# A two-layer graph kernel: products ahead of the first load, one fold moved to VectorE, two loads moved, the last row's norm reordered, the last block's norm halved

**Profiler page.** How to read it: one execution, slowest core, us unless ns; L and a number is a source line. 1 busy time by engine, 2 the same in 40 slices (tenths; PEclk the granted TensorE clock), 3 DMA queues, 4 the chain that set the end, 5 groups by cost and what they waited for, 6 DMA issues and landing times.

```text
span 584.8 us, 5197 instructions
## 1 busy us (share of the span) xinstructions
PE 562.9 (96%) x1742; PEld 321.4 (55%) x1742; DVE 480.1 (82%) x539; ACT 511.8 (88%) x542; POOL 90.2 (15%) x78
## 2 busy tenths in 40 slices
PE   6999999898999999999999999999999999986996
PEld 5888888464655555555555555555555555533442
DVE  4767777997879898988988898989898989758952
ACT  3778888699987998999799979997999799889894
POOL 1799999600000000000000000000000000000000
PEclk9999999999999999999999999999999999998999
DMA  4891000598788888888878779887888874464012
GB/s 168 321 418 54 20 1 0 180 392 326 285 298 301 314 305 310 306 298 304 313 299 314 298 284 324 303 335 279 329 308 304 292 291 160 165 241 143 1 54 90
DMA packets 22986, 142.25 MB, mean 243 GB/s; under 512 B 2704, under 2 KB 2864, under 8 KB 6576
## 3 DMA queue, kind: packets, MB, share of 16 engines
q1 hardware_dynamic: 22672, 141.65, 64.8%
q10 hardware_dynamic: 288, 0.27, 0.2%
HBM read 139.81 MB, written 2.10 MB: 243 GB/s over the span
## 4 chain that ended last, share of the span: by engine, by line
PE 83%; ACT 9%; DVE 5%; issue 2%; DMA 1%; ACTq 0%; DVEq 0%
PE l_ps L374 32%; PE acc_ps L341 16%; PE hw_ps L310 5%; PE hw_ps L312 5%; PE hw_ps L311 5%; PE acc_ps L334 4%; PE acc_ps L332 4%; PE acc_ps L333 4%; ACT wt L465 2%; DVE wt L596 2%; ACT wt L470 2%; ACT wt L482 1%; ACT wt L475 1%; PE acc_ps L288 1%; DVE wt L602 1%
## 5 line engine op out<-in xcount | busy, mean ns | idle before, releaser
L374 PE MATMUL l_ps<-wt,msg 128*128 128x512 f32 x512 | 231.2, 595 | 4.4 <-DVE msg L633 4.4
L374 PEld LDWEIGHTS l_ps<-wt,msg 128*128 128x128 f32 x512 | 97.1, 191 | 117.2 <-issue 110.4
L596 DVE SCALAR_TENSOR_TENSOR wt<-wt 128x2048 f32<-128x2048 f32 x64 | 148.2, 2315 | 0.0
L465 ACT ACTIVATE wt<-wt 128x2048 f32<-128x2048 f32 x64 | 121.5, 1898 | 7.7 <-DVE wt L596 7.6
L470 ACT ACTIVATE wt<-wt 128x2048 f32<-128x2048 f32 x64 | 122.4, 1913 | 2.0
L341 PE MATMUL acc_ps<-row_in,x 128*128 128x512 f32 x264 | 118.3, 592 | 0.0
L482 ACT ACTIVATE wt<-wt 128x2048 f32<-128x2048 f32 x39 | 74.1, 1901 | 26.3 <-DVE wt L602 26.3
L602 DVE SCALAR_TENSOR_TENSOR wt<-wt 128x2048 f32<-128x2048 f32 x39 | 89.1, 2284 | 8.5 <-ACT wt L470 8.5
L452 ACT ACTIVATE prods<-hw_ps,node 128x128 f32<-128x128 f32 x256 | 73.1, 372 | 20.1 <-PE hw_ps L312 18.6
L341 PEld LDWEIGHTS acc_ps<-row_in,x 128*128 128x128 f32 x264 | 50.1, 190 | 61.6 <-issue 61.2
L569 DVE SCALAR_TENSOR_TENSOR part_acc<-hw_ps,node,part_acc 128x128 f32<-128x128 f32 x224 | 60.8, 343 | 21.1 <-PE hw_ps L312 21.1
(11 more groups left out here) (64 smaller groups left out, 382.5 us busy)
## 6 DMA issues: line engine op xcount, KB each, us to landing
row_in<-adjT_dram SPq DMA_DIRECT2D x64, 1024.0 KB, 6.7
wt<-adjT_dram SPq DMA_DIRECT2D x64, 1024.0 KB, 4.8
x_in<-xT_dram SPq DMA_DIRECT2D x8, 256.0 KB, 3.5
x_row<-xT_dram SPq DMA_DIRECT2D x8, 256.0 KB, 5.9
outT_dram<-sumT SPq DMA_DIRECT2D x8, 256.0 KB, 2.0
W_in<-W_dram SPq DMA_DIRECT2D x3, 256.0 KB, 4.7
W_in<-W_dram ACTq DMA_DIRECT2D x1, 256.0 KB, 3.7
B_sb<-B_dram SPq DMA_DIRECT2D x1, 256.0 KB, 4.9
```

Of the source, the lines that this page charges most:

```text
L374: mm = pe.matmul(l1_ps[:, t % L1_BANKS, :], msg[:, c % 2, k, :], wt[t % WT_RING][:, k, :], start=(k == 0), stop=(k == CH - 1))
L465: act.activation(w[:, :, :], w[:, :, :], ACT.Ln, bias=TINY).then_inc(ln_made, 1)
L596: dve.scalar_tensor_tensor(out=w, in0=w, scalar=1.0, in1=w, op0=ALU.is_lt, op1=ALU.mult).then_inc(mask_made, 1)
```

**Timings so far.**

| | before |
|---|---|
| median of 3 runs | 587.53 us (587.17 to 588.13) |
| profiled execution, time | 586.65 us |
| profiled execution, span | 584.8 us |
| PE busy | 562.9 us (96%) |
| ACT busy | 511.8 us (88%) |
| DVE busy | 480.1 us (82%) |
| POOL busy | 90.2 us (15%) |

**Computes.**

```python
# layer 0
node = x @ W1                                    # 16 factors per node
hw   = einsum('nc,kcf->nkf', x, W2)
x0   = einsum('nk,nkf->nf', node, hw)
x1   = layernorm(x + relu(adj @ x0 + node @ b))
# layer 1
msg  = x1 @ W + B
sens = exp(-(1.0 / adj - 1.0) ** 2 / (2.0 * 0.5 * 0.5))
out  = layernorm(x1 + where(adj < 1.0, sens, 0.0) @ msg)
```

**Modification.** Eight products of a constant tile run on TensorE before anything is loaded, W1 is loaded ahead of the first part of W2, and the first products are ordered so that the remainders are needed later. The second half of the last block's fold goes from GpSimd to VectorE, behind the first mask. The two late weight slots are loaded in steps 6 and 10, not 3 and 4, and the remainders of `x0` are made one per split tile in the order 3, 5, 7, 1. In the last row's norm the square, the variance, the scaling, the messages and their copy each come one to three steps earlier in their engines' lists; the square of weight tile 56 goes from ScalarE to VectorE. The last column tile, and the norm of the last output block, are done in two halves of 256 columns.

```diff
+DVE_FROM = 56
+LATE_AT = (6, 10)
+WARM_UP = 8
     def on_dve(m):
-        if m < FIRST_EVEN or m >= LAST_EVEN:
-            return m >= LAST_EVEN
-        return m % NB in DVE_SQUARED
+        return m >= FIRST_EVEN and (m >= DVE_FROM or m % NB in DVE_SQUARED)
+    lo_order = [g for g in SPLIT if g in SPLIT_FIRST] + [g for g in SPLIT if g not in SPLIT_FIRST]
+    def row_added_step(r):
+        return NB * (r + 1) + (3 if r < NB - 1 else 2)
...
@@ sync
-                if i == 3:
+                if i == LATE_AT[0]:
                     sp.wait_ge(sum_step, NB * STEPS)
-                    sp.wait_ge(fold_step, NB * FOLDS)
-                if 3 <= i < 3 + LATE_SLOTS:
-                    load_wt(WT_RING - LATE_SLOTS + i - 3)
+                    sp.wait_ge(fold_step, NB * FOLDS - FOLDS // HALF)
+                    sp.wait_ge(last_fold_step, FOLDS // HALF)
+                if i in LATE_AT:
+                    load_wt(WT_RING - LATE_SLOTS + LATE_AT.index(i))
...
@@ tensor
+            def last_col_tile(half):
+                pe.wait_ge(sum_added, LAST - L1_BANKS + 1 if half == 0 else LAST)
+                pe.wait_ge(wts_made, LAST + 1)
+                cols = slice(half * HALF_BW, (half + 1) * HALF_BW)
+                for k in range(CH):
+                    mm = pe.matmul(last_ps[half], msg[:, (NB - 1) % 2, k, :], wt[LAST % WT_RING][:, k, cols],
+                                   start=(k == 0), stop=(k == CH - 1))
+                mm.then_inc(col_tile_done, 1)
+            pe.wait_ge(mean_w_filled, 1)
+            for n in range(WARM_UP):
+                pe.matmul(hw_ps[1][:, 0, 0, :], mean_w[:, :], mean_w[:, :], start=True, stop=True)
             pe.wait_ge(w1_in, 16)
             node_product(0)
...
-                if g == 4 and 1 <= r <= NB:
+                if g == 4 and 1 <= r < NB or i == TILES + 3:
                     messages(r - 1)
...
-                if g == 1 and 1 <= r <= NB:
+                if g == 1 and 1 <= r < NB or i == TILES:
                     variance(r - 1)
...
+            last_col_tile(0)
+            centre2(NB - 2)
+            variance2(NB - 3)
+            last_col_tile(1)
+            variance2(NB - 2)
+            centre2(NB - 1)
+            centre2(NB)
+            variance2(NB - 1)
+            variance2(NB)
@@ scalar
+            act.dma_start(W1_sb[:, :], W1).then_inc(w1_in, 16)
             load_W2(act, 0)
-            act.dma_start(W1_sb[:, :], W1).then_inc(w1_in, 16)
...
-                if g == 1 and 1 <= r <= NB:
+                if g == 1 and 1 <= r < NB:
                     square(r - 1)
-                if g == 2 and 1 <= r <= NB:
+                if g == 2 and 1 <= r < NB or i == TILES + 1:
                     inverse_root(r - 1)
                 for t in exps_at.get(i, []):
                     take_ln(t)
                     take_inverse(t)
+                if i == TILES:
+                    square(NB - 1)
...
@@ vector
+            def last_fold():
+                dve.wait_ge(prods_made, NB * GROUPS)
+                left = K // 2
+                step = 0
+                while left:
+                    out = x0[:, NB * CH - 1:NB * CH, :] if left == 1 else prods[:, 1, 0:left, :]
+                    at_least(dve, last_fold_step, step)
+                    dve.tensor_tensor(out, prods[:, 1, 0:left, :], prods[:, 1, left:2 * left, :],
+                                      ALU.add).then_inc(last_fold_step, 1)
+                    step = step + 1
+                    left //= 2
...
             mask(0)
-            remainders = [g for g in SPLIT]
+            last_fold()
+            remainders = [g for g in lo_order]
...
-                if g == 5 and 1 <= r <= NB:
+                if g == 5 and 1 <= r < NB:
                     copy_messages(r - 1)
-                if g == 3 and 1 <= r <= NB:
+                if g == 3 and 1 <= r < NB or i == TILES + 2:
                     scale_row(r - 1)
...
                 for t in exps_at.get(i - 1, []):
                     if on_dve(t):
                         take_square(t)
+                if i == TILES + 2:
+                    copy_messages(NB - 1)
                 for t in masks_at.get(i, []):
                     mask(t)
...
-                    while remainders and remainders[0] <= (i + SPLIT_LEAD if i + SPLIT_LEAD < NB else NB):
+                    if remainders:
                         remainder_of_x0(remainders.pop(0))
                     split_row_tile(i + SPLIT_LEAD)
@@ gpsimd, fold(g)
-                for c2 in range(HALF):
+                for c2 in range(HALF if g < NB - 1 else 1):
```

More of the change, by code:

```diff
@@ L87, in gnn_kernel, with unit, width @@
     act_tiles = [m for m in range(TILES) if not on_dve(m)]
-    STEP_COUNT = TILES + COL_LAG + 1
+    lo_order = [g for g in SPLIT if g in SPLIT_FIRST] + [g for g in SPLIT if g not in SPLIT_FIRST]
+    LAST = TILES - 1
+    HALF_BW = BW // 2
+    UNITS = NB + 1
+    def unit(u):
+        if u < NB - 1:
+            return slice(u * BW, (u + 1) * BW)
+        first = (NB - 1) * BW + (u - NB + 1) * HALF_BW
+        return slice(first, first + HALF_BW)
+    def width(u):
+        return BW if u < NB - 1 else HALF_BW
+    def row_added_step(r):
+        return NB * (r + 1) + (3 if r < NB - 1 else 2)
     masks_at = {}
@@ L153, in gnn_kernel @@
         msg_ps = var_ps.rearrange("p (c f) -> p c f", f=P)
-        yc2_ps = [(acc_ps[:, 0, :], acc_ps[:, 1, :], yc_ps[:, :])[j % 3] if j < NB - 2 else l1_ps[:, j % 2, :]
-                  for j in range(NB)]
+        yc2_ps = [(acc_ps[:, 0, :], acc_ps[:, 1, :], yc_ps[:, :])[u % 3] for u in range(NB - 2)]
+        yc2_ps += [l1_ps[:, 0, :], l1_ps[:, 1, 0:HALF_BW], acc_ps[:, 0, 0:HALF_BW]]
+        var2_ps = [var_ps[:, :] for u in range(NB - 1)]
+        var2_ps += [acc_ps[:, 1, 0:HALF_BW], var_ps[:, 0:HALF_BW]]
+        last_ps = [l1_ps[:, LAST % L1_BANKS, 0:HALF_BW], l1_ps[:, (LAST - 1) % L1_BANKS, 0:HALF_BW]]
         const_in = sem("const_in")
@@ L177, in gnn_kernel @@
         fold_step = sem("fold_step")
+        last_fold_step = sem("last_fold_step")
         sum_step = sem("sum_step")
@@ L272, in _ @@
                     load_wt(t + WT_RING)
[L273 to L276, removed]
+            for u in range(UNITS):
+                sp.wait_ge(out_made, u + 1)
+                sp.dma_start(outT[:, unit(u)], sumT[:, unit(u)]).then_inc(out_stored, 16)
+            sp.wait_ge(out_stored, 16 * UNITS)
         @block.tensor
@@ L293, in hidden @@
                 s = g % 2
-                pe.wait_ge(x_lo_made, g + 1)
+                pe.wait_ge(x_hi_made, g + 1)
                 for n in range(GROUPS):
@@ L305, in hidden @@
                         if g == 0:
-                            pe.wait_ge(w2_lo_made, q + 1)
+                            pe.wait_ge(w2_hi_made, q + 1)
                         out = hw_ps[half][:, n % banks, :, :]
@@ L310, in hidden @@
                         pe.matmul(out, x_hi[:, s, nodes], W2_hi[:, ks, :], start=True, stop=False)
-                        pe.matmul(out, x_hi[:, s, nodes], W2_lo[:, ks, :], start=False, stop=False)
-                        pe.matmul(out, x_lo[:, s, nodes], W2_hi[:, ks, :], start=False,
+                        if n == 0 and half == 0:
+                            pe.wait_ge(x_lo_made, g + 1)
+                        pe.matmul(out, x_lo[:, s, nodes], W2_hi[:, ks, :], start=False, stop=False)
+                        if g == 0:
+                            pe.wait_ge(w2_lo_made, q + 1)
+                        pe.matmul(out, x_hi[:, s, nodes], W2_lo[:, ks, :], start=False,
                                   stop=True).then_inc(hw_made[half], 1)
@@ L326, in row_tile @@
                     n = split_tiles.index(i)
-                    pe.wait_ge(x0_lo_made, SPLIT.index(g) + 1)
+                    pe.wait_ge(x0_lo_made, lo_order.index(g) + 1)
                     pe.wait_ge(adj_lo_made, n + 1)
@@ L337, in row_tile @@
                         pe.wait_ge(sum_step, (g + 1) * STEPS)
-                        pe.wait_ge(fold_step, (g + 1) * FOLDS)
+                        pe.wait_ge(fold_step, (g + 1) * FOLDS - (FOLDS // HALF if g == NB - 1 else 0))
+                        if g == NB - 1:
+                            pe.wait_ge(last_fold_step, FOLDS // HALF)
                     pe.wait_ge(row_tile_in[i % ROW_RING], 16 * (i // ROW_RING + 1))
@@ L376, in col_tile, with centre2, variance2 @@
                 mm.then_inc(col_tile_done, 1)
[L378 to L388, removed]
+            def last_col_tile(half):
[6 more added lines that the diff above has]
+                mm.then_inc(col_tile_done, 1)
+            def centre2(u):
+                pe.wait_ge(sum_added, TILES - NB + u + 1)
+                if u < NB - 2:
+                    at_least(pe, out_made, u - 2)
+                if u == UNITS - 1:
+                    pe.wait_ge(out_made, 4)
+                pe.matmul(yc2_ps[u], centre_w[:, :], sumT[:, unit(u)], start=True, stop=True).then_inc(yc2_made, 1)
+            def variance2(u):
```

(104 more changed lines are left out.)

**Outcome.** Faster: a run takes 1.0% less time than it did.

| | before | after |
|---|---|---|
| median of 4 runs | 587.65 us (587.17 to 588.13) | 581.01 us (580.35 to 582.13) |
| ratio | | 0.9895 (95% interval 0.988 to 0.991) |
| profiled execution, time | 586.65 us | 581.59 us |
| profiled execution, span | 584.8 us | 579.7 us |
| PE busy | 562.9 us (96%) | 565.7 us (98%) |

The account below looks back on a forecast made before the run. The prediction took TensorE, busy 96% of the span, to bound the kernel. Its terms summed as 3 + 2 + 5.5 + 1.5 = 12 us gained, so 575.5 us, range 571.5 to 580.5.

Parts of the forecast that it names:

- the start: TensorE's first products: idle products in the idle 5.31 us should bring the faster pace forward; about 3 us gained.
- the first row: At the first mask: with the fold behind it, ScalarE's chain of the first weights starts sooner; 2 us gained.
- the last row: TensorE's wait for messages and sixteen products behind: early copy should remove both; of 6 to 8 us about 5.5 stay.
- the halves: From the last tile's start to the last scaling, 11.1 us: halves shorten it by about 1.5 us.
- The way to a slower end: VectorE, standing at the early copy, delays next mask some 5 us and ScalarE's last weights; about 590 us, slower 0.04.

**Why the prediction was right in direction and too high in size.**

The change made the kernel faster, as forecast, but by 6.6 us (587.65 to 581.01 us, ratio 0.9895, 0.988 to 0.991), not 12, and 581.0 us lies half a microsecond above the range of 571.5 to 580.5. The prediction added up four gains: the start 3 us, the first row 2, the last row 5.5, the halves 1.5. All four came out smaller. The largest miss, 2.8 us, is at the last row: the prediction named ScalarE's weights as the next limit, but let them take back only 0.5 to 2.5 us of what TensorE would gain there, and they took 4.9.

**Main cause of the gain.** TensorE no longer stands still behind the last row, where it waited 4.41 us for the messages and then worked at a lower clock (0.67 granted from 535.5 to 540.0 us). With the last row's norm back in its old steps that wait came back with 3.51 us, and the kernel took 583.07 us, 2.6 us more than with the whole change (ratio 0.9939). With the square of weight tile 56 back on ScalarE the messages stayed early, but the weights behind them came late: TensorE waited 3.85 us where the changed kernel waits 1.06, and the kernel took 584.37 us, 3.2 us more (ratio 0.995). Both act on the same stretch, and needn't add up. Leaving out the idle products (581.38 us, ratio 0.9908), or putting the first row's part back (582.61 us, ratio 0.9909), cost about 0.8 us each, too little to be told from nothing.

Along the two profiled executions the gain builds up thus: 1.4 us at the first row tile (104.16 to 102.73 us), 1.6 us after the first row, 4.3 us at the start of the last column tile (571.30 to 566.99 us), 4.8 us at the end of the last scaling. The prediction took it that a gain at the start reaches the end, since TensorE is full in between; that held, with 1.6 us at 145 us and still 1.6 at 507 us. Against the prediction, term by term:

- *The start, 3 us: mis-sized.* In the profiled executions it gave 1.4 us; by the run without idle products, 0.9 us of the first row's earlier start come with the earlier W1 and the order of the products. The step that failed is that the idle products would bring the fast pace forward to the first real ones. The node products still took 1.73 us, and the products behind 0.63 us until 10 us, while the fast pace came at 12.7 us before. In the six executions traced with the same idle products the rise lay between about 5 and 10.2 us, and the idle products held the node products back from 3.87 to 4.57 us. Why the pace stayed low behind 3.8 us of idle products in five of the six, no run shows. The Trainium skill's page "TensorE: Matmul & The Clock Gate", section "What's actually happening", says that the number of slow products differs from run to run of the same kernel; these traces agree: none to nine of the products of 512 columns were slow, and the first row tile started from 101.40 to 102.78 us.
- *The first row, 2 us: the mechanism was right, the gain was taken back.* The mask fell from 4.32 to 2.28 us and ScalarE's chain began earlier, so that row tile 10 started 3.06 us earlier, start included. The prediction saw that ScalarE bounds this stretch, but not what TensorE's wait for it would do to the clock. Before, TensorE waited 2.14, 1.49 and 0.47 us here; now it waited 0.28 us and then 2.22 us for ScalarE's square, and behind that the granted clock stood at 0.51 for 3 us: 1.45 us lost, 0.17 us of gain left. With that wait filled by products the row tile took 3.60 us for 5.05, and the kernel 579.55 us, 1.4 us less by the ratios (0.9872 against 0.9895, the intervals just overlap), with a mean granted clock of 0.999 in all four timed executions, where the changed kernel had 0.994 to 0.997.
  The Trainium skill's page "SBUF — State Buffer", section "Who interferes with whom", states that an instruction of VectorE with two inputs in SBUF contends with one of GpSimd that reads SBUF. The traces agree for the mask and the fold: the mask took 4.32 us in both kernels that had the fold beside it, and 2.28 us without; the first three steps of the fold took 6.8 us beside the mask, and 4.6 us otherwise.
- *The last row, 5.5 us: mis-sized, by what ScalarE takes back.* The wait and the slow products did go, and column tile 58 started 9.2 us earlier (544.78 to 535.59 us). Without the 1.6 us from before, 7.6 us were won here, inside the 6 to 8 us that the prediction counted. But only 2.7 us of them were left at the last column tile. From 522.8 to 563.8 us ScalarE was busy 40.1 of 41 us, and TensorE got new waits of 6.0 us in all, for sums that stood behind ScalarE's inverses. In the kernel before, ScalarE had been busy 36.9 of the same 41 us: 4.1 us of idle time were all that it had to give in this stretch. With three quarters of the inverse of the last six tiles left out, two of the four waits went and the others shrank to 0.45 and 0.44 us, and the kernel took 576.38 us, 4.3 us less by the ratios: ScalarE's load is what set them.
- *The halves, 1.5 us: mis-sized.* From the start of the last column tile to the end of the last scaling it is 10.56 us now (566.99 to 577.55) and was 11.08. Behind the tile's last product the halves do save 2.3 us (7.64 us before, 574.74 to 582.38; 5.39 us after, 572.16 to 577.55). But another block's norm products now stand between the two halves of the tile, which lasts 5.17 us in place of 3.44. No run took this part by itself.
- *The way to a slower end* did not come. The prediction feared that VectorE, held up at the early copy of the messages, would delay the next mask by some 5 us; it stood only 0.43 us there, and the next logarithm waited 1.41 us for its mask.

The gains sum to 4.8 us at the last scaling and 5.1 us over the whole span; the medians differ by 6.6 us because the profiled execution of before lies 1.0 us under its median and the one of after 0.6 us over.

**What to carry to other kernels.**

When a wait is taken from an engine, price the gain at the next limit, by its idle time in that very stretch: ScalarE had 4.1 us free in 41 before the change and 0.9 us after it, so a gain of 7.6 us on TensorE had to shrink, and a single instruction of 1.9 us taken off the full engine was worth about as much (3.2 us) as the new order of the rest (2.6 us). A wait can cost more than its length: in four of five traces the clock fell behind a wait of 2.2 us and the next eight products took 1.2 to 1.5 us longer; idle products in the wait kept it up in the run that had them. Idle products ahead of the work gave 0.5 to 1.9 us in the traces, less than the 3 us that the prediction put on the start.

**What the runs showed that was not expected.**

- A wait of about 2 us on TensorE has two outcomes. Behind the wait of 2.2 us the next eight products took 5.05, 5.03, 4.78, 5.12 and 3.60 us in five executions; before the change, behind one of 2.14 us, the next products ran at 0.39 to 0.47 us each, as elsewhere. In the run without idle products it was another wait, of 1.93 us near the end, behind which a column tile took 4.24 us for 3.60, and so in the run with the first row's part put back (4.16 us); in the changed kernel, behind the same wait, it took 3.60. What decides between the two, no run shows.
- The granted clock of the records doesn't show the slow start: from 8 to 10 us it reads 1.00 in both kernels, while products take 0.63 us that later take 0.40. That these products ran at the lower level was read from their durations alone.
- One square of 1.9 us moved to VectorE was worth 3.2 us. Putting it back made ScalarE wait 2.36 us for VectorE and TensorE 3.85 us for both, and the granted clock behind that wait was 0.50 from 537.4 to 541.0 us.
